# New engine orders, the queries' pair masks on ScalarE, first loads from two queues, the last drive in two halves

### Which function is being tuned?

```python
c = x @ W_base.T + b_base + 2.0 * sum_e(w[:, e] * (x @ As[e].T) @ Bs[e].T)      # 256 -> 256, rank 16
q, k, v = (silu(causal_conv4(c @ W.T, taps)) for W, taps in (...))              # 16 heads of 16
beta = sigmoid(c @ Wb.T)
q, k = l2norm(q) / 4, l2norm(k)
for t in range(256):                                # the delta rule, per sequence and head
    v_new = (v[t] - k[t] @ S) * beta[t]
    S = S + outer(k[t], v_new)
    o[t] = q[t] @ S
x = x + rmsnorm(o, o_norm_w) @ Wo.T
z = x @ (sum_g(cond[:, g] * weight[g]) * mask).T + bias
y = square(relu(z @ W_fc.T)) @ W_proj.T             # 256 -> 1024 -> 256
x = x + spikes(y) / 5                               # 5 steps of a neuron = 5 thresholds on y
```

### What does the change do?

All four lists of pieces (TensorE, ScalarE, VectorE, GpSimd) are laid out anew; the multiset of real pieces is the same, and the fillers are 20 in place of 28 (and 10 in place of 13 early matmuls). The queries' masks are written by ScalarE (`mask_query_pairs`) in place of GpSimd. Five of the first loads are issued by ScalarE's queue, the constants are loaded in two parts, and the rest of the order of loads differs. The last window's drive is made in two halves of 128 channels, the second in the chain's bank; VectorE compares each half straight from PSUM, and each half is stored by itself.

```diff
--- before.py
+++ after.py
@@ -25,7 +25,7 @@
 
 
 CONST_COLUMNS = {"ident": P, "parity": 2, "other_sign": 2, "member": 2, "two_rows": 2, "pair": 4, "own_state": 64, "causal": 32, "pick": 16,
-                 "strict": HALF * HALF, "fold": 64, "gather": 88}
+                 "fold": 64, "gather": 88, "strict": HALF * HALF}
 
 
 def spike_thresholds():
@@ -103,7 +103,7 @@
         for name, n in CONST_COLUMNS.items():
             const[name] = cst[:, at:at + n]
             at += n
-        ident = const["ident"]
+        ident, SMALL = const["ident"], at - CONST_COLUMNS["strict"]
         col = sb("col", [P, 3 * CB * TAPS + 2 * CB + 1 + B])
         taps = col[:, 0:24].rearrange("p (n a k) -> p n a k", n=3, a=CB)
         bcol, b2col, normcol, cond_rows = col[:, 24:26], col[:, 26:28], col[:, 28:29], col[:, 29:33]
@@ -197,62 +197,64 @@
         (x2_ready, cond_ready, wo_ready, pick_ready, map_ready, out_ready) = map(sem, (
             "x2_ready", "cond_ready", "wo_ready", "pick_ready", "map_ready", "out_ready"))
         hid_ready = [sem("hid_ready0"), sem("hid_ready1")]
-        (dve_seq, pool_seq, spare_ready) = map(sem, ("dve_seq", "pool_seq", "spare_ready"))
-
-        EARLY = 13
+        (dve_seq, pool_seq, spare_ready, last_full, strict_loaded) = map(sem, ("dve_seq", "pool_seq", "spare_ready", "last_full", "strict_loaded"))
+
+        EARLY = 10
+        LAST = NW - 1
         edges = spike_thresholds()
 
         TENSOR_PLAN = """
-            lora 0, y 0, k 0, v 0, q 0, lora 1, fillgram 8, y 1, gates 0, k_tok 0, q 1, k 1, v_tok 0, map 0,
-            map 1, gram 0, map 2, map 3, gates 1, v 1, lora 2, gram 1, y 2, solved 0, fillstate 1, k 2,
-            add_state 0, answer_own 0, v_tok 1, old 1, v 2, answer_state 1, q 2, solved 1, k_tok 1, k_tok 2,
...
-            drive 4, old 15, answer_state 14, answer_state 15, oT 6, solved 15, z_tok 5, x2 6, z 5,
-            answer_own 14, answer_own 15, fc0 5, z_tok 6, fc1 5, z 6, drive0 5, drive 5, oT 7, fc0 6, x2 7,
-            fc1 6, z_tok 7, drive0 6, z 7, drive 6, fc0 7, fc1 7, drive0 7, drive 7"""
+            lora 0, y 0, k 0, q 0, lora 1, v 0, y 1, lora 2, gates 0, fillgram 3, q 1, k 1, k_tok 0, y 2,
+            v_tok 0, gram 0, k 2, q 2, gates 1, v 1, fillgram 3, gram 1, v 2, map 0, v_tok 1, fillstate 2,
+            solved 0, map 1, add_state 0, answer_own 0, map 2, old 1, k_tok 1, map 3, solved 1, answer_state 1,
...
+            add_state 14, oT 6, z_tok 5, old 15, answer_state 14, answer_own 14, x2 6, z 5, solved 15, z_tok 6,
+            answer_state 15, answer_own 15, fc1 5, z 6, fc0 5, fc1 6, fc0 6, oT 7, drive0 5, x2 7, drive 5,
+            z_tok 7, drive0 6, z 7, drive 6, fc0 7, fc1 7, drive0 7, drive 7"""
         SCALAR_PLAN = """
-            lora 0, y 0, k 0, q 0, v 0, lora 1, silu_k 0, silu_q 0, square 0, silu_v 0, y 1, tanh 0, k_tok 0,
-            q 1, k 1, silu_q 1, map 0, silu_k 1, square 1, map 1, map 2, map 3, tanh 1, v 1, lora 2, place 0,
-            y 2, update 0, silu_v 1, k 2, v 2, q 2, k_tok 1, lora 3, update 1, k_tok 2, place 1, osq 0,
-            silu_q 2, y 3, update 2, silu_v 2, lora 4, silu_k 2, k 3, square 2, q 3, v 3, tanh 2, update 3,
...
-            x2 5, drive 4, oT 6, update 15, z_tok 5, x2 6, z 5, osq 7, fc0 5, z_tok 6, fc1 5, z 6, drive 5,
-            oT 7, fc0 6, x2 7, fc1 6, z_tok 7, z 7, drive 6, fc0 7, fc1 7, drive 7"""
+            lora 0, y 0, k 0, q 0, lora 1, silu_k 0, v 0, silu_q 0, square 0, lora 2, y 1, tanh 0, silu_v 0,
+            pair_q 0, q 1, k 1, k_tok 0, silu_q 1, y 2, silu_k 1, square 1, k 2, q 2, pair_q 1, v 1, tanh 1,
+            silu_v 1, v 2, place 0, map 0, update 0, map 1, silu_q 2, map 2, k_tok 1, map 3, update 1, pair_q 2,
+            k_tok 2, lora 3, osq 0, silu_k 2, square 2, lora 4, y 3, place 1, tanh 2, update 2, silu_v 2, v 3,
...
+            z_tok 6, osq 7, fc1 5, z 6, fc0 5, fc1 6, oT 7, fc0 6, x2 7, drive 5, z_tok 7, z 7, drive 6, fc0 7,
+            fc1 7, drive 7"""
         VECTOR_PLAN = """
-            conv_k 0, pick 0, conv_q 0, conv_v 0, pair_k 0, turn 0, norm 0, lanes 0, conv_q 1, conv_k 1,
-            v_tok 0, weigh 0, grid 0, inva 0, pair_k 1, invb 0, turn 1, invc 0, invd 0, inve 0, weigh 1, grid 1,
-            conv_v 1, lanes 1, keep 0, inva 1, invb 1, v_tok 1, right 1, invc 1, invd 1, inve 1, keep 1,
...
-            right 13, normal 5, spikes 3, v_tok 4, keep 13, right 14, sums 6, keep 14, normal 6, right 15,
-            spikes 4, sums 7, normal 7, spikes 5, spikes 6, spikes 7"""
+            pick 0, conv_k 0, conv_q 0, pair_k 0, conv_v 0, turn 0, norm 0, lanes 0, conv_q 1, conv_k 1,
+            v_tok 0, grid 0, weigh 0, inva 0, pair_k 1, invb 0, turn 1, invc 0, conv_v 1, invd 0, inve 0,
+            grid 1, weigh 1, conv_q 2, keep 0, v_tok 1, conv_k 2, lanes 1, right 1, inva 1, invb 1, keep 1,
...
+            spikes 3, normal 5, keep 12, right 13, keep 13, sums 6, right 14, normal 6, keep 14, spikes 4,
+            right 15, sums 7, normal 7, spikes 5, spikes 6, spikes 7"""
         GPSIMD_PLAN = """
-            head 1, pair_q 0, pair_q 1, norm 1, head 2, mask 0, mask 1, output 0, head 3, root 0, pair_q 2,
-            head 4, norm 2, pair_q 3, root 1, x2 0, x2 1, norm 3, pair_q 4, root 2, x2 2, root 3, norm 4, x2 3,
-            root 4, x2 4, root 5, root 6, x2 5, x2 6, root 7, x2 7"""
+            head 1, output 0, norm 1, head 2, head 3, mask 0, mask 1, root 0, norm 2, root 1, x2 0, head 4,
+            x2 1, root 2, x2 2, norm 3, root 3, norm 4, x2 3, root 4, x2 4, root 5, root 6, x2 5, x2 6, root 7,
+            x2 7"""
 
         def pieces(plan):
             return [(piece.split()[0], int(piece.split()[1])) for piece in plan.split(",")]
@@ -321,25 +323,27 @@
 
             sp.dma_start(AsT[:, :, :], w_as).then_inc(rank_loaded, 16)
             load_x(0)
-            sp.dma_start(col[:, :], columns).then_inc(columns_loaded, 16)
-            sp.dma_start(WbaseT[:, :, :], w_base).then_inc(base_loaded, 16)
             sp.dma_start(BsT[:, :], w_bs).then_inc(mix_loaded, 16)
-            for n, s in enumerate("kqv"):
-                sp.dma_start(WqkvT[:, n, :, :], w_qkv[:, n, :, :]).then_inc(weight_loaded[s], 16)
-            sp.dma_start(cst[:, :], consts).then_inc(const_loaded, 16)
+            sp.dma_start(WqkvT[:, 1, :, :], w_qkv[:, 1, :, :]).then_inc(weight_loaded["q"], 16)
+            load_x(1)
             sp.dma_start(WbetaT[:, :, :], w_beta).then_inc(weight_loaded["beta"], 16)
-            for c in range(1, len(CHUNKS)):
+            sp.dma_start(cst[:, SMALL:], consts[:, SMALL:]).then_inc(strict_loaded, 16)
+            for c in range(2, len(CHUNKS)):
                 load_x(c)
             sp.dma_start(map_w, w_map).then_inc(map_loaded, 16)
             sp.dma_start(maskT[:, :, :], mask_map).then_inc(map_loaded, 16)
             sp.dma_start(WoT[:, :, :], w_o).then_inc(late_loaded, 16)
             sp.dma_start(WfcT[:, :, :], w_fc).then_inc(late_loaded, 16)
             sp.dma_start(WprojT[:, :, :], w_proj).then_inc(late_loaded, 16)
-            for g in range(NW):
+            for g in range(NW - 1):
                 sp.wait_ge(out_ready, g + 1)
                 sp.dma_start(out[g].rearrange("p a b t -> p (a b t)"), out_sb[:, g % 2, :]).then_inc(out_stored[g % 2], 16)
+            for a in range(CB):
+                sp.wait_ge(out_ready, NW + a)
+                sp.dma_start(out[NW - 1, :, a].rearrange("p b t -> p (b t)"), out_sb[:, LAST % 2, a * P:(a + 1) * P]
+                             ).then_inc(out_stored[LAST % 2], 16)
             for r in range(2):
-                sp.wait_ge(out_stored[r], 16 * (NW // 2))
+                sp.wait_ge(out_stored[r], 16 * (NW // 2 + (r == LAST % 2)))
 
         @block.gpsimd
         def _(pool):
@@ -431,7 +435,7 @@
                         then(last)
                 last.then_inc(root_ready, 1)
 
-            STEPS = {"head": next_head, "output": scale_output, "norm": key_norm, "pair_q": lambda c: mask_pairs(pool, c, 1), "root": root, "mask": mask_map_rows,
+            STEPS = {"head": next_head, "output": scale_output, "norm": key_norm, "root": root, "mask": mask_map_rows,
                      "x2": add_residual}
             for kind, n in pieces(GPSIMD_PLAN):
                 STEPS[kind](n)
@@ -582,6 +586,7 @@
                 after(scaled[c])
                 if c == 0:
                     dve.wait_ge(blank_ready, 1)
+                    dve.wait_ge(strict_loaded, 16)
                 turned = cells(solve, c).rearrange("p h (s r) -> p s h r", r=HALF)
                 scale = lane_scale[:, 0:n, :].rearrange("p h (u r) -> p u h r", u=1).broadcast_to([P, HALF, n, HALF])
                 if n == 2:
@@ -717,6 +722,25 @@
                     scalar=1.0 / NUM_STEPS, in1=x_window(g).rearrange("p a b t -> p (a b) t"),
                     op0=ALU.mult, op1=ALU.add).then_inc(out_ready, 1)
 
+            def last_spikes(g):
+
+                dve.wait_ge(out_ready, g - 1)
```

(103 more changed lines are left out.)

20 lines of the change are left out of this document (removed).

### What did one profiled run look like?

How to read it: one execution, slowest core, us unless ns; L and a number is a source line. 1 busy time by engine, 2 the same in 40 slices (tenths; PEclk the granted TensorE clock), 3 DMA queues, 4 the chain that set the end, 5 groups by cost and what they waited for, 6 DMA issues and landing times.

```text
span 233.4 us, 10776 instructions; the slowest of 8 cores (227.7 to 233.4 us)
## 1 busy us (share of the span) xinstructions
PE 209.2 (90%) x4682; PEld 184.7 (79%) x4682; DVE 152.4 (65%) x370; ACT 120.5 (52%) x301; POOL 95.2 (41%) x231
## 2 busy tenths in 40 slices
PE   8769989789799889799899998899899979999991
PEld 8658988577677688698798896698789968889890
DVE  0084999999999945899988985759632523404034
ACT  2457693552659965524677342662643533553440
POOL 2016075795108955981259603740514023141000
PEclk9999999997999955999999999999999999999999
DMA  5999800000000000000000000000000000000000
GB/s 111 240 339 315 285 4 6 0 3 3 1 3 3 4 3 3 4 6 3 6 0 7 3 25 3 27 6 4 3 25 6 27 3 3 28 3 22 3 22 22
DMA packets 3934, 9.23 MB, mean 40 GB/s; under 512 B 560, under 2 KB 2224, under 8 KB 3504
## 3 DMA queue, kind: packets, MB, share of 16 engines
q1 hardware_dynamic: 3888, 8.55, 12.3%
HBM read 7.50 MB, written 1.05 MB: 37 GB/s over the span
## 4 chain that ended last, share of the span: by engine, by line
PE 55%; DVE 23%; issue 7%; ACT 4%; DMA 4%; POOL 4%; SPq 2%; DVEq 0%; ACTq 0%; POOLq 0%
PE banks L1233 11%; PE banks L1243 11%; PE banks L1121 6%; DVE acc L463 4%; DMA xT<-x 4%; PE banks L1191 3%; PE banks L1030 3%; PE banks L1106 3%; PE banks L1070 3%; PE banks L1215 3%; DVE prod L630 2%; PE banks L1085 2%; DVE solved_rows L635 2%; DVE solve L598 2%; PE banks L1053 2%
## 5 line engine op out<-in xcount | busy, mean ns | idle before, releaser
L463 DVE SCALAR_TENSOR_TENSOR acc<-pre,col,acc 128x256 f32<-128x256 f32 (+1 forms) x90 | 32.6, 430 | 11.0 <-ACT acc L781 10.4
L309 POOL TENSOR_SCALAR by_pair<-kq,cst 128x512 f32<-128x512 f32 (+1 forms) x20 | 28.3, 1429 | 14.0 <-PE banks L1070 10.8
L1233 PE MATMUL banks<-region,WfcT 128*128 128x128 f32 x256 | 31.8, 278 | 1.2 <-ACT k_tok L840 0.8
L1233 PEld LDWEIGHTS banks<-region,WfcT 128*128 128x128 f32 x256 | 29.7, 192 | 2.4 <-ACT k_tok L840 1.0
L1030 PE MATMUL banks<-yT,WqkvT 128*128 128x256 f32 (+1 forms) x120 | 25.0, 356 | 1.9 <-ACT yT L762 0.7
L1030 PEld LDWEIGHTS banks<-yT,WqkvT 128*128 128x128 f32 x120 | 19.5, 196 | 4.8 <-issue 1.1
L863 ACT ACTIVATE update<-banks,cst 128x128 f32<-128x128 f32 x64 | 18.2, 371 | 8.2 <-PE banks L1121 8.1
L410 POOL TENSOR_TENSOR xT<-region,xT 128x256 f32<-128x256 f32 x8 | 6.8, 845 | 32.8 <-ACT region L886 32.8
L674 DVE TENSOR_TENSOR state<-banks,cst 128x512 f32<-128x512 f32 x15 | 10.2, 683 | 12.8 <-PE banks L1151 12.3
L1243 PE MATMUL banks<-region,WprojT 128*128 128x128 f32 x128 | 16.3, 280 | 0.2 <-ACT region L926 0.2
L424 POOL TENSOR_SCALAR small<-small 128x16 int32<-128x16 int32 x8 | 2.4, 303 | 34.0 <-DVE small L686 33.8
(11 more groups left out here) (124 smaller groups left out, 453.9 us busy)
## 6 DMA issues: line engine op xcount, KB each, us to landing
region<-w_map SPq DMA_DIRECT2D x1, 2048.0 KB, 13.3
WfcT<-w_fc SPq DMA_DIRECT2D x1, 1024.0 KB, 15.8
WprojT<-w_proj SPq DMA_DIRECT2D x1, 1024.0 KB, 18.1
out<-region SPq DMA_DIRECT2D x8, 128.0 KB, 1.7
WqkvT<-w_qkv SPq DMA_DIRECT2D x3, 256.0 KB, 6.1
xT<-x SPq DMA_DIRECT2D x3, 256.0 KB, 9.5
cst<-consts SPq DMA_DIRECT2D x1, 330.0 KB, 6.8
xT<-x SPq DMA_DIRECT2D x2, 128.0 KB, 5.9
```

The costliest lines, as they stand in the source:

```text
L309: last = eng.tensor_scalar(by_pair[:, 0:n, :, at:at + HALF], kq[:, 0:n, :, i, :], const["pair"][:, pair:pair + 1], None, ALU.mult)
L463: done[a] = tick(dve.scalar_tensor_tensor(out=part, in0=pre[:, c % 2, s, a * B:(a + 1) * B, k:k + n], scalar=taps[:, s, a, k:k + 1], in1=p ...
L1233: last = pe.matmul(dst[:, f * P:(f + 1) * P], WfcT[:, k, at:at + P], zT[:, g % 2, k * P:(k + 1) * P], start=(k == 0), stop=(k == CB - 1))
```

### How long did it take before?

| | before |
|---|---|
| time, median of 3 runs (lowest to highest) | 240.05 us (235.21 to 244.14) |
| profiled execution: its own time, and its span on the slowest core | 235.26 us, 233.4 us |
| spans of the eight cores, granted TensorE clock | 227.7 to 233.4 us, 0.968 to 0.996 |
| busy TensorE, VectorE, ScalarE, GpSimd | 209.2, 152.4, 120.5, 95.2 us |
| idle TensorE before the second piece of x | 2.3 us |
| loads of x landing after issue (256 KB, 128 KB pieces) | 9.5, 5.9 us |
| last store, 128 KB, to landing (median of 8) | 1.7 us |

### Faster or slower?

Run time went down by 4.3%.

| | before | changed |
|---|---|---|
| median of 4 runs (lowest to highest) | 238.01 us (235.21 to 244.14) | 225.69 us (224.19 to 226.33) |
| ratio to before, 95% interval | | 0.957 (0.9505 to 0.9638) |
| profiled execution, and its span on the slowest core | 235.26 us, 233.4 us | 225.42 us, 223.6 us |
| spans of the eight cores | 227.7 to 233.4 us | 219.9 to 223.6 us |
| last product to the end, mean of the eight cores | 5.24 us | 5.02 us |

The kernel is 4.3% faster, about 10 us. On a second chip the same kernel gave 0.9524 (0.942 to 0.9628).

A forecast was written before the change was run, and what follows sets the result against it. It took TensorE as busiest but not everywhere the limit, with VectorE nearly full from 30 to 70 us. Loads 2.3, fillers 1.0, end 1.4 and middle 0.6 sum to 5.3 us: 235.3 becomes 230.0 us, range 225.5 to 236.5.

The forecast's parts named there:

- the middle of the kernel: Query masks move from GpSimd to ScalarE, GpSimd's roots and norms come earlier, new orders; counted at 0.6 us.
- The bound of 12.2 us on ScalarE: Middle: the query masks cost ScalarE at most 12.2 us, where it was busy 47 of 80 us.
- The strongest way to the slower side: Half of ScalarE's masks exposed (6.1 us), clock falls again with fewer fillers (6.8 us): 242.9 us; slower had 0.13.
- The loads: Start: two load queues and an earlier second piece of x remove TensorE's wait before it; 2.3 us gained.
- The fillers: Start: three fillers instead of eight (1.95 us) by the second piece of x; 1.0 us, work behind partly awaiting VectorE.
- The end: After the last product: last drive in halves, no ScalarE copy, only six passes of 128 columns left; 1.4 us gained.
- the overlap: End: the first half's passes run under the other half of the last 3.74 us of products; part of 1.4 us.

### Why was the prediction right in direction and too small?

The prediction said 230.0 us (225.5 to 236.5), that is 5.3 us less than before; the kernel took 225.7, some 10 us less. It was right that the kernel gets faster. The time lies in its range, but only 0.2 us above the lower end, and with one term short by some 7 us that is luck. Its sum had four terms. Two of them were clearly mis-sized, one each way, and a third was priced from one core.

**The main cause.** The kernel is faster mainly because TensorE stands idle less in the middle, under the new orders with the queries' masks off GpSimd: 12.4 us instead of 17.7 before its last product (mean of the cores). The prediction counted 0.6 us for the middle of the kernel, for GpSimd freed of the masks and for the new orders together, and gave no working for it. That is the term that failed: the middle carries most of the gain, some 7.7 of 9.4 us by the mean span of the cores (an estimate: 9.4 less 0.7 for the loads, 0.8 for eight fillers and 0.2 for the end, as measured below). TensorE's products are the same in both kernels but for fillers and early matmuls, which hold it for 10.6 us instead of 13.0. The new lists put the first window's residual at 88.9 us where it stood at 104.7, behind masks and a root on GpSimd, and TensorE's feed-forward products start at 100.4 instead of 115.0 us. From 130 to 170 us TensorE is then busy 39.85 of 40 us instead of 37.26.

**It is the orders together with the moved masks, neither alone.** With the old orders and no query masks at all, on any engine, the kernel took 235.0 to 235.9 us, no less than before in time and 1.6 us less by the mean span of the cores: moving work off an engine that is not the limit gave little by itself. Old orders with the masks on ScalarE took 243.6 us, with TensorE waiting for ScalarE. The new orders with all masks back on GpSimd took 235.1 us, where before took 236.5 us or more on the same chip, and kept 2.6 of some 9.4 us by the mean span; with the last three sets of masks back there, the ratio to before was 0.987, and 4.0 of 9.4 us were kept. How much work TensorE did in two stretches shows where each part counts. The figures are its busy time less half of the part at the lower clock, an estimate, as means of the cores in one execution each:

| kernel | 30 to 110 us | 110 to 200 us |
|---|---|---|
| before | 66.5 | 85.1 |
| old orders, no query masks | 68.8 | 84.9 |
| old orders, masks on ScalarE | 59.6 | 84.9 |
| new orders, all masks on GpSimd | 63.0 | 85.4 |
| new orders, last three sets of masks on GpSimd | 65.5 | 85.7 |
| changed | 69.6 | 86.8 |

Three more traces, of the changed kernel again and with the end or the loads undone, show 69.2 to 70.4 and 86.1 to 86.6. Up to 110 us, most of the lead is there under the old orders too if no engine writes masks. From 110 us on the old orders add nothing to it, and the new ones add most of theirs only with the masks on ScalarE. The new lists count on masks that take 0.65 us each on ScalarE (1.43 on GpSimd) and on a VectorE that is not slowed by GpSimd. The earlier feed-forward work alone is not enough: with the last three sets of masks on GpSimd those products start at 100.5 us as a mean of the cores, against 98.0 in the changed kernel and 112.6 before. That it is what fills TensorE's waits in the changed kernel is read from the traces; no run moved it by itself.

**The masks' price.** The bound of 12.2 us on ScalarE held: they took 11.1. The strongest way to the slower side was put at 242.9 us, with half of them exposed and another loss of clock. The changed kernel shows neither; the old lists with the masks on ScalarE came to 243.6 us, with TensorE 21.3 us at the lower clock instead of 9.0 (mean of the cores, up to the last product). The clock was no gain: TensorE spent 11.1 us at the lower of its two levels after and 9.0 before.

**The loads** were put at 2.3 us, by the 2.32 us that TensorE stood before the second piece of x, which was the eleventh issue of its queue and not the tenth. That was the wait of the slowest core: in the same execution four cores stood there 1.9 to 2.4 us and the other four under 0.1. After the change the mean of that wait is 0.45 us instead of 1.12, but TensorE now stands 0.94 us before the first piece, where it had not stood at all. With all loads back on one queue the kernel lost 0.7 us by the mean span and 2 to 3 us by the ratios, which overlap; so the term has its sign, and its size is between these. The trace of that kernel shows which cores lost: four that stood 3.1 to 4.1 us before the piece, ran at the lower clock from 13 to 16 us on and spanned 224.1 to 228.0 us. The four that stood 0.6 to 2.0 us kept the higher clock there and spanned 220.2 to 221.6, no more than the changed kernel's 219.9 to 223.6. Nor does the recurrence start sooner with the change: its first update comes at 49.1 us after as at 49.2 before, and at 49.0 to 49.5 on those four cores. So waits of 0.6 to 2.0 us cost nothing there, and the loss went with the lower clock, as far as one execution shows. That VectorE, full from 30 to 70 us, is what swallows the wait is argued and not shown.

**The fillers** were put at 1.0 us, and eight of them put back cost 0.8 by the mean span, with a standard error of 0.4.

**The end** was put at 1.4 us, and this step failed. From the last product to the end it is 5.02 us instead of 5.24, and with the last drive whole again the kernel was no slower. What failed first is the overlap. The step let the first half's passes run under the other half of the last products. But the last products are two half banks in four parts, so only the last quarter, 0.93 us of 3.74, runs beside the first half's six passes of 1.9 us, and VectorE starts the second half 1.07 us after its product is done. Nor do passes of 128 columns cost half of those of 256: four took 1.27 us instead of 1.80, 0.32 each instead of 0.45. So from the last product to the end of the last pass it is 2.98 us, where the ScalarE copy and six long passes took 3.05. The Trainium skill's page "VectorE: DVE Perf Modes", section "The TRN2 errata", states a fixed cost per instruction, and a higher one when the source is PSUM (120 cycles against 58, plus one cycle per column where no faster mode applies). By it half the columns from PSUM would cost 0.79 of the whole from SBUF (248 against 314 cycles, an estimate). The trace has 0.71.

### What carries over to other kernels?

Where engines walk through fixed lists, freeing an engine or cutting a cost pays only if the other engines' lists are laid out for it: try the lighter load under the old order first, at no cost at all, to see what it can give by itself. When the busiest engine still has waits in the middle, look for independent work that some small instruction on a side engine holds back, and follow that instruction's place in its list. Look at a wait on every core before it is priced: one core's can be twice the mean. Before splitting a last step in two, price the short passes from a row of their own size, and check that the first half has time to finish under what is left.

### What did the runs show of the hardware?

VectorE is slower while GpSimd writes the masks, but not in all its instructions. The groups by form, in the kernel before and then in the changed one (keys' masks, scores read from PSUM, a product of two tiles in SBUF):

```profile
L309 DVE TENSOR_SCALAR by_pair<-kq,cst 128x512 f32<-128x512 f32 x12 | 7.5, 682 | 0.0
L557 DVE TENSOR_TENSOR scores<-banks,cst 128x1024 f32<-128x1024 f32 x3 | 3.7, 1224 | 1.5 <-PE banks L1070 1.1 <-DVE acc L463 0.2
...
L610 DVE TENSOR_TENSOR prod<-solve 128x384 f32<-128x384 f32 x3 | 2.2, 732 | 0.1
```

```profile
L311 DVE TENSOR_SCALAR by_pair<-kq,cst 128x512 f32<-128x512 f32 x12 | 5.0, 481 | 0.4 <-DVE acc L467 0.2 <-DVE compact L659 0.2
L561 DVE TENSOR_TENSOR scores<-banks,cst 128x1024 f32<-128x1024 f32 x3 | 3.6, 1206 | 0.0
...
L615 DVE TENSOR_TENSOR prod<-solve 128x384 f32<-128x384 f32 x3 | 1.7, 556 | 0.1
```

The keys' masks fall from 0.68 to 0.48 us, the product from 0.73 to 0.56, the scores stay at 1.22 and 1.21. Over the kernels with masks on GpSimd, the keys' masks took 0.71 us on average wholly under such masks and 0.48 clear of GpSimd. The 0.71 is a mixture: 47 of those 128 took 0.47 to 0.48 us all the same, and the others 0.62 to 0.97. Transposes, reductions and passes that read PSUM took the same in both (0.71 and 0.71 for the Gram's transpose). The Trainium skill's page "SBUF — State Buffer", section "Who interferes with whom", says that VectorE shares one pair of ports with GpSimd, and that only instructions with two inputs in SBUF or in a two-port mode contend for it. The trace agrees for most forms, by these numbers, though one product of two tiles in SBUF took 0.43 us under a mask and 0.42 clear of it.

With all masks on GpSimd, four cores stayed at the lower level for 20 to 24 us in which TensorE showed as busy throughout (all but 0.6 us, on one of them); the other four cores, with the same program, had 3.4 to 6.8 us of it there.
